# Tail sums in the output bank, transposes in row pairs, and a VectorE share of the position copy in a two-layer attention kernel

## The chip, the cores and the metric

One core of a Trainium2 chip runs the whole program. The metric is the device time of one execution in microseconds: 4910.57 as the median of three runs (4908.94 to 4925.14). Engines are named as in the profile: PE is TensorE's matmuls, PEld its weight loads, DVE VectorE, ACT ScalarE, POOL GpSimd, SP SyncE.

## The reference

The input has 2 batches of 64 x 64 positions with 256 channels. Layer 0 is a windowed attention with a gated MLP. Layer 1 takes the 4096 positions of a batch as a sequence: relative-position attention with 4 heads of 64, then a feed-forward over the chosen half of the tokens. Nearly two thirds of the time is the attention of layer 1:

```python
content_score = jnp.einsum('bshd,bthd->bhst', q + u_bias, k)
pos_score = rel_shift(jnp.einsum('bshd,thd->bhst', q + v_bias, p))
score = (content_score + pos_score) / np.sqrt(D)
attn = jax.nn.softmax(score, axis=-1)
ctx = jnp.einsum('bhst,bthd->bshd', attn, v)
```

rel_shift pads a column in front, reads the rows as one line and cuts it anew, so that row s of the position product is shifted by an amount that depends on s.

## The kernel before

The program runs its phases one after the other: qkv, window and MLP of layer 0, the tables of layer 1, flash_phase (line 1958), and the feed-forward. The change is in flash_phase alone.

flash_phase handles 8 head-and-batch pairs, each in 32 tiles of 128 queries. A tile is worked in QT = 4 quarters of CH = 1024 keys, so there are N = 1024 steps. A step works on several quarters at once, at different stages: n for transposes and output sums, n + 6 (AHEAD) for scores, n + 12 (POS) for the position product. Below, a step's number is this n, and a tile's steps are 0 to 3 by n % 4.

The order on every engine is written out by hand, and each engine is a queue in order: an instruction that waits holds all behind it. One step n has on each queue:

- TensorE (line 2211): turn(n) transposes 8 blocks of the exponentials into t_ps (2189). weigh(n-1) adds hi and lo parts times the values into o_ps (2201, 2205). content(n+6) writes q times k into s_ps after added(n+6) (2171). place(n+12) writes the position product into g_ps, two banks of 512 columns, after ACT has copied quarter n+11 out (2137). content_low(n+6) and the low part of place follow, matmuls on 64 rows in pairs (2179, 2144). The last quarter of a tile has 128 more columns, the tail, in tail_ps.
- ScalarE (2300): copy_g(n+11) copies g_ps to g_sb after the end of TensorE's step n-1 (2285), in a tile's step 0 the tail before it (2284). high_part(n) rounds t_ps to f16 (2291). exponentials(n+2) works on scores in place (2297).
- VectorE (2266): add_max(n+5) adds s_ps to the shifted position scores in s_sb and keeps the maximum (2233), in step 2 of a tile also neg_max (2240). take_output in step 0 copies o_ps out (2252), finish in step 1 divides by the sum (2257 to 2263). low_part(n) subtracts hi from t_ps in two halves (2247); each half's end lets TensorE's next turn overwrite four blocks.
- SP (2098): write_g sends a quarter of g_sb to a table in memory; read_pos reads the quarter three back from it along a skewed pattern, which makes the shift. GpSimd stores the results (2316).

PSUM has eight banks: g_ps 2, tail_ps 1, s_ps 2, t_ps 2, o_ps 1.

Of the kernel before, what the change touches and what calls it, by code (L numbers as in the profile page):

```python
# [22 lines left out]
P = 128  # L23
# [1934 lines left out]
def flash_phase(nc, seq, batches, q_tab, k_tab, v_tab, p_tab, g_tab, identity, ctx_out, ahead):  # L1958
# [9 lines left out]
    POS = 12  # L1968
    W = seq + P
    VW = 2 * HD + 1  # L1970
    sc = 1.0 / (math.sqrt(C) * SCORE_SCALE)

    with ExitStack() as ctx:
# [13 lines left out]
        r_sum = m.sb("r_sum", [P, 2])  # L1987
        o_all = m.sb("o_all", [P, 2, VW])
        o_sum = m.sb("o_sum", [P, 2, HD])
        o_out = m.sb("o_out", [P, 2, HD])  # L1990
        g_ps = m.psum("g_ps", [P, CH])
        tail_ps = m.psum("tail_ps", [P, 512])
        s_ps = m.psum("s_ps", [P, CH])
        t_ps = m.psum("t_ps", [P, 8, P])
        o_ps = m.psum("o_ps", [P, 512])
# [9 lines left out]
        pos_in = [m.sem(f"pos_in{s}") for s in range(RING)]  # L2005
        placed, g_copied = m.sem("placed"), m.sem("g_copied")
        scored, added, maxed, exped = m.sem("scored"), m.sem("added"), m.sem("maxed"), m.sem("exped")
        turned, hi_made, lo_half, weighed = m.sem("turned"), m.sem("hi_made"), m.sem("lo_half"), m.sem("weighed")
        o_copied, o_step, ctx_made = m.sem("o_copied"), m.sem("o_step"), m.sem("ctx_made")
        stored = [m.sem(f"stored{p}") for p in range(2)]  # L2010
        ctx.callback(m.clear_semaphores)
        block = ctx.enter_context(nc.Block())

        def head_of(g):

            return g // batches, g % batches

        @block.sync
        def _(sp):
# [54 lines left out]
            def write_g(n):  # L2074
                t, c = n // QT, n % QT
                wide = CH + (P if c == QT - 1 else 0)
                sp.wait_ge(g_copied, n + 1)
                if n >= 4 * QT:
                    sp.wait_ge(added, n - 4 * QT + 1)
                sp.dma_start(g_tab[t % 4, :, c * CH:c * CH + wide], g_sb[:, c * CH:c * CH + wide]).then_inc(g_out[c], 16)  # L2080
# [15 lines left out]
            for i in range(8, 15):  # L2096
                load_piece(0, i)
            for n in range(N + 3):
                if n < N:
                    write_g(n)  # L2100
                if n >= 3:
                    read_pos(n - 3)
                slot = n - POS
                g, at = slot // per_head + 1, slot % per_head
                if slot >= 0 and at % 7 == 1 and at // 7 < 16 and at > 7 and g < heads:
                    if at // 7 == 1:
                        sp.wait_ge(weighed, per_head * (g - 1))
                    load_piece(g, at // 7 - 1)

        @block.tensor  # L2110
        def _(pe):
            def place(n, low_rows):
# [12 lines left out]
                if n >= 1 and not low_rows:  # L2125
                    pe.wait_ge(g_copied, n)
                here, after = slice(i * P, (i + 1) * P), slice(i * P + 1, (i + 1) * P + 1)

# [5 lines left out]

                def high(to, lo, hi):
                    for q, x0, x1, shift in parts(lo, hi):
                        nc.tensor.matmul(to[:, x0 - lo:x1 - lo], qv_sb[:, g % 2, q], p_sb[:, h % 2, 0, shift + x0:shift + x1],  # L2137
                                         start=(x0 == lo), stop=False, skip_group_check=True)

# [10 lines left out]
                if not low_rows:  # L2150
                    if c == QT - 1:
                        high(tail_ps[:, 0:P], seq, W)
                    high(g_ps[:, 0:512], first, first + 512)
                    high(g_ps[:, 512:CH], first + 512, first + CH)
                else:
                    if c == QT - 1:
                        low(tail_ps[:, 0:P], seq, W, 1)
                    low(g_ps[:, 0:512], first, first + 512, 0)
                    low(g_ps[:, 512:CH], first + 512, first + CH, 1).then_inc(placed, 1)
# [24 lines left out]
            def turn(n):  # L2184
                pe.wait_ge(exped, n + 1)
                for k in range(8):
                    if n >= 1 and k % 4 == 0:
                        pe.wait_ge(lo_half, 2 * n - 1 + k // 4)
                    tr = nc.tensor.transpose(t_ps[:, k, :], s_sb[:, n % RING, k * P:(k + 1) * P], id_sb[:])  # L2189
                tr.then_inc(turned, 1)  # L2190

            def weigh(n):
                t, c = n // QT, n % QT
                g, i = t // tiles, t % tiles
                if i == 0 and c == 0:
                    pe.wait_ge(v_in[g % 2], 32 * (g // 2 + 1))
                if c == 0 and t >= 1:
                    pe.wait_ge(o_copied, t)
                pe.wait_ge(hi_made, n + 1)
# [25 lines left out]
        @block.vector  # L2225
        def _(dve):
            def add_max(n):
                t, c = n // QT, n % QT
# [14 lines left out]
            def low_part(n):  # L2243
                dve.wait_ge(hi_made, n + 1)
                for half in range(2):
                    ks = slice(half * 4, half * 4 + 4)
                    nc.vector.tensor_tensor(lo_sb[:, n % 2, ks], t_ps[:, ks], hi_sb[:, n % 2, ks],  # L2247
                                            ALU.subtract).then_inc(lo_half, 1)

            def take_output(t):  # L2250
                dve.wait_ge(weighed, QT * (t + 1))
                nc.vector.tensor_copy(o_all[:, t % 2], o_ps[:, 0:VW]).then_inc(o_copied, 1)

            def finish(t):
                par = t % 2
                dve.wait_ge(o_copied, t + 1)
                nc.vector.reciprocal(r_sum[:, par:par + 1], o_all[:, par, 2 * HD:VW]).then_inc(o_step, 1)
# [7 lines left out]

            for n in range(1 - AHEAD, N + 2):
                if 0 <= n - 1 + AHEAD < N:
                    add_max(n - 1 + AHEAD)
                if n >= 1 and n % QT == 0:
                    take_output(n // QT - 1)  # L2270
                if n >= 2 and n % QT == 1:
                    finish(n // QT - 1)
                if 0 <= n < N:
                    low_part(n)

        @block.scalar
        def _(act):
            def copy_g(n):
                t, c = n // QT, n % QT
                act.wait_ge(placed, n + 1)  # L2280
                if t >= 1:
                    act.wait_ge(g_out[c], 16 * t)
                if c == QT - 1:
                    nc.scalar.activation(g_sb[:, seq:W], tail_ps[:, 0:P], ACT.Copy)
                nc.scalar.activation(g_sb[:, c * CH:(c + 1) * CH], g_ps[:], ACT.Copy).then_inc(g_copied, 1)  # L2285

            def high_part(n):
                act.wait_ge(turned, n + 1)
                if n >= 2:
                    act.wait_ge(weighed, n - 1)  # L2290
                nc.scalar.activation(hi_sb[:, n % 2], t_ps[:], ACT.Copy).then_inc(hi_made, 1)  # L2291

# [16 lines left out]
        def _(pool):  # L2309
            nc.gpsimd.memset(p_sb[:, :, :, 0:2], 0.0).then_inc(zeros_made, 1)  # L2310
            nc.gpsimd.memset(qv_sb[:, :, seq:seq + 2], 0.0).then_inc(zeros_made, 1)
            nc.gpsimd.memset(qh_sb[:, :, seq:seq + 2], 0.0).then_inc(zeros_made, 1)
            for t in range(n_tiles):
                h, b = head_of(t // tiles)
                pool.wait_ge(ctx_made, t + 1)
                pool.dma_start(ctx_out(b, h, t % tiles), o_out[:, t % 2, :]).then_inc(stored[t % 2], 16)  # L2316
# [133 lines left out]
```

## Time and profile before

| | |
|---|---|
| median of three runs | 4910.57 us |
| the profiled execution | 4914.82 us |
| its span in the trace | 4912.9 us |
| granted TensorE clock, mean | 0.977 |
| busy PE, DVE, ACT, POOL | 4598.8 (94%), 3864.4 (79%), 3970.4 (81%), 661.9 us (13%) |
| the largest groups in flash_phase | low part 1319.6, exponentials 1171.8, transposes 1121.9 (280 ns each), position copy 1051.4, high part 1050.6 us |
| first and last transposes of flash_phase | 1106.5 and 4385.8 us |

The shares are of the whole span; flash_phase fills two thirds of it, and there three engines and the DMA queues are busy most of the time. A busy PE counts a matmul from its start to its modelled end, so matmuls that overlap in the array count once, and the distance from one start to the next tells what a matmul takes of the queue. Waits name the engine that came last.

### The profile page before, as it was taken

The page shows a single profiled execution, that of the slowest core. Times are in us where ns is not written, and L with a number is a line of the kernel's source. Part 1 is how long each engine was busy: PE and PEld are TensorE (multiplying, and loading weights), DVE is VectorE, ACT ScalarE, POOL GpSimd, SP SyncE. Part 2 cuts the span into 40 slices and gives each one's busy share as a digit, 9 for nine tenths or more (in the row PEclk, how much of TensorE's full clock was granted, in tenths as well). Part 3 has the DMA queues.
Part 4 walks back from the last instruction along what each step waited for, and adds up shares of the span by engine and source line. Part 5 has one row for each costly group of instructions (what it writes and reads, how often), then busy time and mean ns, then how long its engine had stood idle before and what let it go on. Part 6 is the DMA issues. An engine that isn't in the chain of part 4 may idle for free. (4 is left out here: it accounts for less than half of the span.)

```text
span 4912.9 us, 111359 instructions
## 1 busy us (share of the span) xinstructions
PE 4598.8 (94%) x42376; PEld 3086.3 (63%) x42376; DVE 3864.4 (79%) x7469; ACT 3970.4 (81%) x5063; POOL 661.9 (13%) x740
## 2 busy tenths in 40 slices
PE   7789797869999999999999999999999999978996
PEld 4467565536666666666666666666666666656674
DVE  7689654848888888888888888888888888867676
ACT  3377543649999999999999999999999999964542
POOL 3255432520000000000000000000000000002120
PEclk9999898979999999999999999999999999989998
DMA  6787433789999999999999999999999999961112
GB/s 185 206 193 178 109 103 124 237 273 335 359 363 342 360 356 347 345 352 357 351 355 358 340 347 360 348 361 359 357 340 352 359 339 341 338 216 43 43 34 69
DMA packets 521306, 1367.50 MB, mean 278 GB/s; under 512 B 54080, under 2 KB 238528, under 8 KB 515968
## 3 DMA queue, kind: packets, MB, share of 16 engines
q1 hardware_dynamic: 494016, 1320.13, 76.9%
q0 software_dynamic: 18112, 32.56, 2.6%
q10 hardware_dynamic: 8704, 8.39, 0.9%
q8 instruction: 309, 5.06, 0.4%
q14 instruction: 165, 1.35, 0.1%
HBM read 707.53 MB, written 653.33 MB: 277 GB/s over the span
## 5 line engine op out<-in xcount | busy, mean ns | idle before, releaser
L2247 DVE TENSOR_TENSOR f_lo<-f_t_ps,f_hi 128x512 f16<-128x512 f32 x2048 | 1319.6, 686 | 362.2 <-ACT f_hi L2291 308.8
L2297 ACT ACTIVATE f_s<-f_s,f_neg_max 128x1024 f32<-128x1024 f32 x1024 | 1171.8, 1144 | 3.1 <-DVE f_neg_max L2240 2.9
L2189 PE MATMUL f_t_ps<-f_id,f_s 128*128 128x128 f32 x8192 | 1121.9, 280 | 9.4 <-DVE f_lo L2247 9.4
L2285 ACT ACTIVATE f_g<-f_g_ps 128x1024 f32<-128x1024 f32 x1024 | 1051.4, 1027 | 90.9 <-PE f_g_ps L2144 49.9
L2189 PEld LDWEIGHTS f_t_ps<-f_id,f_s 128*128 128x128 f32 x8192 | 871.8, 140 | 377.4 <-issue 296.1
L2291 ACT ACTIVATE f_hi<-f_t_ps 128x1024 f16<-128x1024 f32 x1024 | 1050.6, 1026 | 13.2 <-PE f_t_ps L2189 12.4
L2233 DVE CUSTOM_DVE_ANT_0 f_s<-f_s_ps,f_s,f_run_max 128x1024 f32<-128x1024 f32 x768 | 979.9, 1276 | 32.1 <-issue 18.7
L2201 PE MATMUL f_o_ps<-f_v,f_hi 128*128 128x129 f16 x8192 | 651.2, 221 | 0.4 <-ACT f_hi L2291 0.4
L2137 PE MATMUL f_g_ps<-first_p,first_qv 128*128 128x512 f16 (+1 forms) x2240 | 617.8, 365 | 28.6 <-DMA first_p<-p_tab 20.4
L2171 PE MATMUL f_s_ps<-f_k,f_qc 128*128 128x512 f16 x2048 | 611.8, 380 | 26.5 <-DVE f_run_max L2233 25.7
L2201 PEld LDWEIGHTS f_o_ps<-f_v,f_hi 128*128 128x128 f16 x8192 | 563.8, 98 | 12.1 <-ACT f_hi L2291 0.5
L2316 POOL DMA_DIRECT2D ctx<-f_o_out x256 | 138.4, 541 | 3192.5 <-DVE f_o_out L2263 3162.8
L2205 PE MATMUL f_o_ps<-f_v,f_lo 128*128 128x65 f16 x8192 | 416.7, 194 | 0.7 <-DVE f_lo L2247 0.7
L2179 PE MATMUL f_s_ps<-f_k_lo,first_qh 64*128 64x512 f16 x1024 | 397.5, 388 | 0.0
L2179 PE MATMUL f_s_ps<-f_k_lo,f_qc 64*128 64x512 f16 x1024 | 397.0, 388 | 0.0
L2144 PE MATMUL f_g_ps<-first_p,first_qv 64*128 64x512 f16 (+3 forms) x1120 | 388.6, 361 | 0.0
L2144 PE MATMUL f_g_ps<-first_p,first_qh 64*128 64x512 f16 (+3 forms) x1120 | 388.5, 361 | 0.0
L2137 PEld LDWEIGHTS f_g_ps<-first_p,first_qv 128*128 128x128 f16 x2240 | 207.7, 98 | 257.0 <-issue 21.9
L2233 DVE CUSTOM_DVE_ANT_0 f_s<-f_s_ps,f_s 128x1024 f32<-128x1024 f32 x256 | 311.4, 1216 | 54.3 <-DMA f_s<-g_tab 51.1
L2179 PEld LDWEIGHTS f_s_ps<-f_k_lo,f_qc 64*128 64x128 f16 x1024 | 94.6, 92 | 407.8 <-issue 407.8
L2205 PEld LDWEIGHTS f_o_ps<-f_v,f_lo 128*128 128x128 f16 x8192 | 347.6, 98 | 0.9 <-DVE f_lo L2247 0.9
L1601 PE MATMUL ffn_p_ps<-ffn_w,ffn_gt 128*128 128x256 f16 x1536 | 174.8, 276 | 14.5 <-DVE ffn_t L1731 9.2
(230 smaller groups left out, 5819.7 us busy)
## 6 DMA issues: line engine op xcount, KB each, us to landing
f_s<-g_tab SPq DMA_DIRECT2D x1024, 512.0 KB, 6.1
g_tab<-f_g SPq DMA_DIRECT2D x768, 512.0 KB, 4.8
g_tab<-f_g SPq DMA_DIRECT2D x256, 576.0 KB, 4.4
qk_t<-qkv_qk_o SPq DMA_DIRECT2D x32, 512.0 KB
q_tab<-tab_qo SPq DMA_DIRECT2D x16, 1024.0 KB, 5.2
win_q<-qk_t POOLq DMA_DIRECT2D x60, 256.0 KB, 8.3
win_v<-v_strips SPq DMA_DIRECT2D x64, 224.0 KB
v_strips<-qkv_v_o SPq DMA_DIRECT2D x128, 88.0 KB
```

What stands on the lines that cost most here:

```text
L2137: nc.tensor.matmul(to[:, x0 - lo:x1 - lo], qv_sb[:, g % 2, q], p_sb[:, h % 2, 0, shift + x0:shift + x1], start=(x0 == lo), stop=False, ski ...
L2144: mm = nc.tensor.matmul(to[:, x0 - lo:x1 - lo], tile[src, g % 2, q], p_sb[src, h % 2, 1, shift + x0:shift + x1], start=False, stop=True, s ...
L2171: nc.tensor.matmul(s_ps[:, half * 512:(half + 1) * 512], qc_sb[:, g % 2, i * P:(i + 1) * P], k_sb[:, g % 2, first:first + 512], start=True ...
L2179: mm = nc.tensor.matmul(s_ps[:, half * 512:(half + 1) * 512], tile[src, g % 2, i * P:(i + 1) * P], k_lo[src, g % 2, c * 512:(c + 1) * 512] ...
L2189: tr = nc.tensor.transpose(t_ps[:, k, :], s_sb[:, n % RING, k * P:(k + 1) * P], id_sb[:])
L2201: nc.tensor.matmul(o_ps[:, 0:VW], hi_sb[:, n % 2, k, :], v_sb[:, g % 2, c * 8 + k, :], start=(c == 0 and k == 0), stop=False, skip_group_c ...
L2205: mm = nc.tensor.matmul(o_ps[:, HD:VW], lo_sb[:, n % 2, k, :], v_sb[:, g % 2, c * 8 + k, HD:VW], start=False, stop=(c == QT - 1 and k == 7 ...
L2233: nc.vector.tensor_tensor_reduce(out=s_sb[:, n % RING], in0=s_ps[:], in1=s_sb[:, n % RING], scale=1.0, scalar=run_max[:, t % 2, c - 1:c] i ...
L2247: nc.vector.tensor_tensor(lo_sb[:, n % 2, ks], t_ps[:, ks], hi_sb[:, n % 2, ks], ALU.subtract).then_inc(lo_half, 1)
L2285: nc.scalar.activation(g_sb[:, c * CH:(c + 1) * CH], g_ps[:], ACT.Copy).then_inc(g_copied, 1)
L2291: nc.scalar.activation(hi_sb[:, n % 2], t_ps[:], ACT.Copy).then_inc(hi_made, 1)
L2297: nc.scalar.activation(s_sb[:, n % RING], s_sb[:, n % RING], ACT.Exp, bias=neg_max[:, t % 2:t % 2 + 1], scale=sc).then_inc(exped, 1)
```

## The change

The tail's 128 columns of the position product go to o_ps, behind the 129 columns of the output sums, and tail_ps goes. take_output copies both out at once (the first three tails have copies of their own), and GpSimd copies the tail on into g_sb. The bank that this frees goes to t_ps, which now has three banks of 8 blocks of 64 queries. A step's transposes fill two of them, one with the queries 0 to 63, one with 64 to 127, and the turn waits only for the first half of the low part before. Each transpose of 128 columns becomes two of 64, on 64 rows each. ScalarE's high part reads both banks in one instruction, and where they are banks 0 and 2 it waits for both halves of the low part before. ScalarE copies only the first bank of g_ps for each odd quarter; VectorE copies the second, in each even step behind add_max. SP and TensorE wait for it where they need that copy. In a tile's last quarter SP now reads before it writes, and that write also waits for the tail.

```diff
+    LEAD = POS // QT
...
-        o_all = m.sb("o_all", [P, 2, VW])
+        o_all = m.sb("o_all", [P, 2, VW + P])
...
-        tail_ps = m.psum("tail_ps", [P, 512])
         s_ps = m.psum("s_ps", [P, CH])
-        t_ps = m.psum("t_ps", [P, 8, P])
+        t_ps = m.psum("t_ps", [P, 3, 8, HD])
...
+        def helped(n):
+
+            return max(n + 1, 0) // 2
+
+        def bank_of(n, i):
+
+            return (2 * n + i) % 3
+
+        def banks(n):
+
+            return sorted((bank_of(n, 0), bank_of(n, 1)))
+
+        def by_half(tile):
+
+            return tile.rearrange("p k (a q) -> p a k q", a=2)
...
                 sp.wait_ge(g_copied, n + 1)
+                if n % 2:
+                    sp.wait_ge(g_helped, helped(n))
+                if c == QT - 1:
+                    sp.wait_ge(tail_made, t + 1)
                 if n >= 4 * QT:
                     sp.wait_ge(added, n - 4 * QT + 1)
                 sp.dma_start(g_tab[t % 4, :, c * CH:c * CH + wide], g_sb[:, c * CH:c * CH + wide]).then_inc(g_out[c], 16)
...
+                last = n % QT == QT - 1
+                if n >= 3 and last:
+                    read_pos(n - 3)
                 if n < N:
                     write_g(n)
-                if n >= 3:
+                if n >= 3 and not last:
                     read_pos(n - 3)
...
                 if n >= 1 and not low_rows:
                     pe.wait_ge(g_copied, n)
+                    if n % 2 == 0:
+                        pe.wait_ge(g_helped, helped(n - 1))
...
+                def high(to, lo, hi, fresh=True):
                     for q, x0, x1, shift in parts(lo, hi):
                         nc.tensor.matmul(to[:, x0 - lo:x1 - lo], qv_sb[:, g % 2, q], p_sb[:, h % 2, 0, shift + x0:shift + x1],
-                                         start=(x0 == lo), stop=False, skip_group_check=True)
+                                         start=(fresh and x0 == lo), stop=False, skip_group_check=True)
...
                 if not low_rows:
                     if c == QT - 1:
-                        high(tail_ps[:, 0:P], seq, W)
+                        if t >= 1:
+                            pe.wait_ge(o_copied, t)
+                        high(o_ps[:, VW:VW + P], seq, W, fresh=t < LEAD)
                     high(g_ps[:, 0:512], first, first + 512)
                     high(g_ps[:, 512:CH], first + 512, first + CH)
                 else:
                     if c == QT - 1:
-                        low(tail_ps[:, 0:P], seq, W, 1)
+                        low(o_ps[:, VW:VW + P], seq, W, 1)
                     low(g_ps[:, 0:512], first, first + 512, 0)
                     low(g_ps[:, 512:CH], first + 512, first + CH, 1).then_inc(placed, 1)
...
             def turn(n):
                 pe.wait_ge(exped, n + 1)
+                if n >= 1:
+                    pe.wait_ge(lo_half, 2 * n - 1)
                 for k in range(8):
-                    if n >= 1 and k % 4 == 0:
-                        pe.wait_ge(lo_half, 2 * n - 1 + k // 4)
-                    tr = nc.tensor.transpose(t_ps[:, k, :], s_sb[:, n % RING, k * P:(k + 1) * P], id_sb[:])
+                    for half, bank in enumerate(banks(n)):
+                        src = slice(half * HD, (half + 1) * HD)
+                        tr = nc.tensor.transpose(t_ps[:, bank, k], s_sb[src, n % RING, k * P:(k + 1) * P], id_sb[src, src])
                 tr.then_inc(turned, 1)
...
-                if c == 0 and t >= 1:
-                    pe.wait_ge(o_copied, t)
+                if c == 0:
+                    pe.wait_ge(o_copied, LEAD + t)
                 pe.wait_ge(hi_made, n + 1)
...
+            def copy_second_bank(n):
+                t, c = n // QT, n % QT
+                dve.wait_ge(placed, n + 1)
+                if t >= 1:
+                    dve.wait_ge(g_out[c], 16 * t)
+                nc.vector.tensor_copy(g_sb[:, c * CH + CH // 2:(c + 1) * CH], g_ps[:, CH // 2:CH]).then_inc(g_helped, 1)
...
             def low_part(n):
                 dve.wait_ge(hi_made, n + 1)
-                for half in range(2):
-                    ks = slice(half * 4, half * 4 + 4)
-                    nc.vector.tensor_tensor(lo_sb[:, n % 2, ks], t_ps[:, ks], hi_sb[:, n % 2, ks],
-                                            ALU.subtract).then_inc(lo_half, 1)
+                for i in range(2):
+                    bank = bank_of(n, i)
+                    half = banks(n).index(bank)
+                    nc.vector.tensor_tensor(by_half(lo_sb[:, n % 2])[:, half], t_ps[:, bank],
+                                            by_half(hi_sb[:, n % 2])[:, half], ALU.subtract).then_inc(lo_half, 1)
+
+            def take_first_tail(j):
+                dve.wait_ge(placed, QT * (j + 1))
+                if j >= 2:
+                    dve.wait_ge(tail_made, j - 1)
+                nc.vector.tensor_copy(o_all[:, (j + LEAD) % 2, VW:VW + P], o_ps[:, VW:VW + P]).then_inc(o_copied, 1)
...
             def take_output(t):
                 dve.wait_ge(weighed, QT * (t + 1))
-                nc.vector.tensor_copy(o_all[:, t % 2], o_ps[:, 0:VW]).then_inc(o_copied, 1)
+                dve.wait_ge(tail_made, min(t + LEAD - 1, n_tiles))
+                wide = VW + P if t + LEAD < n_tiles else VW
+                nc.vector.tensor_copy(o_all[:, t % 2, 0:wide], o_ps[:, 0:wide]).then_inc(o_copied, 1)
 
             def finish(t):
                 par = t % 2
-                dve.wait_ge(o_copied, t + 1)
+                dve.wait_ge(o_copied, LEAD + t + 1)
                 nc.vector.reciprocal(r_sum[:, par:par + 1], o_all[:, par, 2 * HD:VW]).then_inc(o_step, 1)
...
-            for n in range(1 - AHEAD, N + 2):
+            for n in range(1 - POS, N + 2):
+                if n <= 0 and n % QT == 0:
+                    take_first_tail((n + POS) // QT - 1)
                 if 0 <= n - 1 + AHEAD < N:
                     add_max(n - 1 + AHEAD)
+                if n % 2 == 0 and n - 1 + POS < N:
+                    copy_second_bank(n - 1 + POS)
                 if n >= 1 and n % QT == 0:
                     take_output(n // QT - 1)
...
-                if c == QT - 1:
-                    nc.scalar.activation(g_sb[:, seq:W], tail_ps[:, 0:P], ACT.Copy)
-                nc.scalar.activation(g_sb[:, c * CH:(c + 1) * CH], g_ps[:], ACT.Copy).then_inc(g_copied, 1)
+                mine = CH // 2 if n % 2 else CH
+                nc.scalar.activation(g_sb[:, c * CH:c * CH + mine], g_ps[:, 0:mine], ACT.Copy).then_inc(g_copied, 1)
 
             def high_part(n):
                 act.wait_ge(turned, n + 1)
                 if n >= 2:
                     act.wait_ge(weighed, n - 1)
-                nc.scalar.activation(hi_sb[:, n % 2], t_ps[:], ACT.Copy).then_inc(hi_made, 1)
+                first, second = banks(n)
+                if n >= 1 and second - first == 2:
+                    act.wait_ge(lo_half, 2 * n)
+                nc.scalar.activation(by_half(hi_sb[:, n % 2]), t_ps[:, first:second + 1:second - first], ACT.Copy
+                                     ).then_inc(hi_made, 1)
...
+            def tail(j):
+                pool.wait_ge(o_copied, j + 1)
+                if j >= 1:
+                    pool.wait_ge(g_out[QT - 1], 16 * j)
+                nc.gpsimd.tensor_copy(g_sb[:, seq:W], o_all[:, (j + LEAD) % 2, VW:VW + P]).then_inc(tail_made, 1)
+
+            for j in range(LEAD):
+                tail(j)
             for t in range(n_tiles):
                 h, b = head_of(t // tiles)
+                if t + LEAD < n_tiles:
+                    tail(t + LEAD)
                 pool.wait_ge(ctx_made, t + 1)
                 pool.dma_start(ctx_out(b, h, t % tiles), o_out[:, t % 2, :]).then_inc(stored[t % 2], 16)
```

## Rows read from the trace of the kernel before

**Rows 1.** Windows view: stretch, length, busy us of each engine, PE clock, DMA share, GB/s.
```profile
1300.00:1550.00 250.00, 249.70 (x2575) 165.53 (x2574) 212.32 (x415) 242.94 (x256) 10.80 (x20) 1.00 0.98 356
```

**Rows 2.** Waits, 1106 to 4351 us: engine line, releaser, us in total, times, longest.
```profile
DVE f_lo L2247 <- ACT f_hi L2291: 300.6, 503, 1.4
ACT f_g L2284 <- PE f_g_ps L2144: 55.0, 253, 1.9
DVE f_s L2233 <- DMA f_s<-g_tab: 9.1, 13, 1.8
```

**Rows 3.** Timeline, one step: start, length, engine, line, operation, output<-inputs, count, idle before.
```profile
1698.92 1.28 DVE L2233 CUSTOM_DVE_ANT_0 f_s<-f_s_ps,f_s,f_run_max 128x1024 f32<-128x1024 f32 x1
...
1700.12 0.16 DVE L2257 RECIPROCAL f_r_sum<-f_o_all 128x1 f32<-128x1 f32 x1
...
1701.77 1.09 PE L2189 MATMUL f_t_ps<-f_id,f_s 128*128 128x128 f32 x8
1701.88 1.03 ACT L2285 ACTIVATE f_g<-f_g_ps 128x1024 f32<-128x1024 f32 x1
1702.01 1.27 DVE L2233 CUSTOM_DVE_ANT_0 f_s<-f_s_ps,f_s,f_run_max 128x1024 f32<-128x1024 f32 x1
...
1702.89 1.02 ACT L2291 ACTIVATE f_hi<-f_t_ps 128x1024 f16<-128x1024 f32 x1
...
1703.33 0.15 DVE L2240 TENSOR_SCALAR f_neg_max<-f_run_max 128x1 f32<-128x1 f32 x1
...
1703.41 0.59 PE L2171 MATMUL f_s_ps<-f_k,f_qc 128*128 128x512 f16 x2
...
1703.84 0.60 PE L2137 MATMUL f_g_ps<-first_p,first_qv 128*128 128x256 f16 x3
1703.95 1.29 DVE L2247 TENSOR_TENSOR f_lo<-f_t_ps,f_hi 128x512 f16<-128x512 f32 x2 [0.47 <-ACT f_hi L2291]
...
1704.38 0.39 PE L2179 MATMUL f_s_ps<-f_k_lo,f_qc 64*128 64x512 f16 x1
1704.38 0.39 PE L2179 MATMUL f_s_ps<-f_k_lo,first_qh 64*128 64x512 f16 x1
...
1705.03 1.02 ACT L2285 ACTIVATE f_g<-f_g_ps 128x1024 f32<-128x1024 f32 x1
1705.16 1.22 DVE L2233 CUSTOM_DVE_ANT_0 f_s<-f_s_ps,f_s 128x1024 f32<-128x1024 f32 x1
```

**Rows 4.** Timeline, the next step and the start of the first step of a tile.
```profile
1704.91 1.09 PE L2189 MATMUL f_t_ps<-f_id,f_s 128*128 128x128 f32 x8
...
1708.17 1.09 PE L2189 MATMUL f_t_ps<-f_id,f_s 128*128 128x128 f32 x8
1708.28 0.28 ACT L2284 ACTIVATE f_g<-f_tail_ps 128x128 f32<-128x128 f32 x1 [0.18 <-PE f_g_ps L2144]
...
1708.45 1.02 ACT L2285 ACTIVATE f_g<-f_g_ps 128x1024 f32<-128x1024 f32 x1
...
1709.36 1.03 ACT L2291 ACTIVATE f_hi<-f_t_ps 128x1024 f16<-128x1024 f32 x1
```

**Rows 5.** Timeline, before the first transposes, where TensorE waits for VectorE.
```profile
1098.38 1.28 DVE L2233 CUSTOM_DVE_ANT_0 f_s<-f_s_ps,f_s,f_run_max 128x1024 f32<-128x1024 f32 x1 [2.53 <-PE f_s_ps L2179]
...
1099.73 1.03 PE L2171 MATMUL f_s_ps<-f_k,f_qc 128*128 128x512 f16 x2 [0.96 <-DVE f_run_max L2233]
```

**Rows 6.** Groups by form: 512-column PSUM copies of other stages; busy us, mean ns, idle.
```profile
L935 DVE COPY mlp_ct<-mlp_t_ps 128x512 f32<-128x512 f32 x16 | 10.9, 682 | 18.5 <-PE mlp_t_ps L792 18.5
...
L885 ACT ACTIVATE mlp_ct<-mlp_t_ps 128x512 f32<-128x512 f32 x16 | 9.6, 597 | 37.9 <-PE mlp_t_ps L792 37.9
```

**Rows 7.** Timeline, the drain: two turns that follow each other.
```profile
4381.92 1.16 PE L2189 MATMUL f_t_ps<-f_id,f_s 128*128 128x128 f32 x8 [1.22 <-DVE f_lo L2247]
...
4385.01 1.16 PE L2189 MATMUL f_t_ps<-f_id,f_s 128*128 128x128 f32 x8 [1.21 <-DVE f_lo L2247]
```

**Rows 8.** Tile f_s, 1550 to 1630 us, where a head's tables are loaded: landings.
```profile
DMA to landing us min/median/max: 4.9/6.4/8.7
```

More of the change, by code:

```diff
@@ L2006, in flash_phase @@
         placed, g_copied = m.sem("placed"), m.sem("g_copied")
+        g_helped = m.sem("g_helped")
         scored, added, maxed, exped = m.sem("scored"), m.sem("added"), m.sem("maxed"), m.sem("exped")
@@ L2009, in flash_phase @@
         o_copied, o_step, ctx_made = m.sem("o_copied"), m.sem("o_step"), m.sem("ctx_made")
+        tail_made = m.sem("tail_made")
         stored = [m.sem(f"stored{p}") for p in range(2)]
@@ L2133, in parts @@
                             if x1 > x0]
-                def high(to, lo, hi):
+                def high(to, lo, hi, fresh=True):
                     for q, x0, x1, shift in parts(lo, hi):
                         nc.tensor.matmul(to[:, x0 - lo:x1 - lo], qv_sb[:, g % 2, q], p_sb[:, h % 2, 0, shift + x0:shift + x1],
-                                         start=(x0 == lo), stop=False, skip_group_check=True)
+                                         start=(fresh and x0 == lo), stop=False, skip_group_check=True)
                 def low(to, lo, hi, half):
```

## The prediction

> **What bounds the kernel now.** I read the page's slices first: slices 9 to 35 are one stage, flash_phase, where PE, ACT and DMA all show nines, so the shares decide nothing. The windows view says the same in numbers [rows 1]: in 250 us PE is busy 249.7, ACT 242.9, DVE 212.3, DMA 98%. Then the waits [rows 2]: VectorE waits for ScalarE's high part (300.6 us in all), ScalarE waits for TensorE at the tail copy (55.0), VectorE for a landing only 9.1. What ends last must be read from one step of the timeline [rows 3]. I use these names: A is the start of VectorE's score sum, C of ScalarE's product copy, H of its high part, L of VectorE's low part. P is the end of TensorE's step (its low place matmuls).
>
> TensorE's turn starts at 1701.77 and at 1704.91, 3.14 us apart, with nothing between them but its own queue. The step with the tail matmuls takes 3.26 (1704.91 to 1708.17) [rows 3, 4]. A tile (four steps) is 3 x 3.15 + 3.26 = 12.71 us. The other engines lean on that: H at 1702.89 comes when the eight transposes end (1701.77 + 1.09), 1.01 after C. Where the tail copy has made ScalarE late, H follows C by 0.91 alone (1708.45 to 1709.36) [rows 4]: 0.91 is what ScalarE itself needs. So TensorE's queue is the bound, and ScalarE is not.
>
> Close behind lies a loop over two steps, with its price in rows 3: A to the content matmuls 1.40 (1702.01 to 1703.41), content to place 0.43 (1703.84), place to the low content 0.54 (1704.38), that to the next C 0.65 (1705.03), C to H 1.01, H to L 1.06 (1702.89 to 1703.95), L to A 1.21 (1703.95 to 1705.16). The sum is 6.30 for two steps, 3.15 a step. Two of its terms are TensorE's own lateness. Where TensorE is idle the content starts 1.35 after A (1098.38 to 1099.73) [rows 5]; and C to H can be 0.91. The loop can thus run at 1.35 + 0.43 + 0.54 + 0.65 + 0.91 + 1.06 + 1.21 = 6.15.
>
> **The change part by part.**
>
> Paired transposes. Eight matmuls of 128 columns become sixteen of 64 on half the rows each, in pairs. Pairs on different row halves start together here: both low content matmuls stand at 1704.38 [rows 3]. Eight transposes span 1.09 and the last of them 0.28 (the table's mean), so (1.09 - 0.28)/7 = 0.115 each and 0.92 of the queue; half the columns in concurrent pairs gives an estimate of 0.45 to 0.5. Bounds: 0.45, and 0.92 if only one of a pair runs at a time. TensorE's step falls from 3.15 to some 2.7, below the loop. It is no longer the bound, and 0.45 a step is all taken from its slack.
>
> *From the skill.* The trace has content to place 0.43 but place to low content 0.54 for the same 1024 columns: 0.1 more where the row tiling changes. The Trainium skill, TensorEngine Tiling (Array Packing), Key Properties, says a change of tiling mode drains the engine; the trace agrees. The turn now joins the low place matmuls in one mode and the drain moves behind it, so the count stays and the sum is the same. The Trainium skill, TensorE: Matmul & The Clock Gate, LDWEIGHTS, counts a weight load by its columns, whatever the rows: the sixteen loads still have 128 columns, and by it the turn may stay at about 0.9. That is my third rival.
>
> The third bank of t_ps. Turn n now waits for the first half of low part n-1 only. In steady state nobody waited there, so nothing. In the drain (the last 11 or 12 steps, no place work) the loop turn, high, low, turn is 3.09 a step (4381.92 to 4385.01) [rows 7]. It loses about 0.5 of transposes: -0.55 x 11 = -6 us.
>
> ScalarE's half copy. On even steps its copy is 512 elements, 0.597 instead of 1.027 [rows 6]. That is 0.43 less, but in the even step. The loop above passes through ScalarE on every second step only; there are two such loops, one through the even copies and one through the odd. The saving lies in the one that has slack. Its own time falls to about 2.9 and 2.5 a step.
>
> Tail. ScalarE's tail copy goes; it delayed the main copy in one step of four (1708.28 to 1708.45 [rows 4]), and TensorE's queue was the longer there. TensorE's extra 0.11 for tail matmuls stays, but in the last step of a tile, whose place feeds the loop with slack. VectorE's take_output gets 128 columns more (estimate 0.13, in even steps) and GpSimd a small copy; both hide in the same slack: VectorE's queue work is 212.3/250 x 12.71 = 10.8 a tile [rows 1], plus two copies at 0.60 and 0.13 it is 12.1.
>
> The second-bank copy, the part that costs. A VectorE copy of 512 fp32 from PSUM takes 0.682 [rows 6]. It stands in even steps behind add_max, and TensorE's place of that same step (the first write into g_ps) waits for it, with content_low, the low place matmuls and the next turn queued behind that wait. The next VectorE operation can start 1.20 after A (1698.92 to 1700.12) [rows 3]. So in the first step of a tile the copy ends at A + 1.88, and with the 0.07 from VectorE's end to TensorE's start [rows 5] the place starts at A + 1.95. It would have started at 1.35 + 0.43 = 1.78: +0.17. In the third step neg_max comes first: it starts 1.32 after A (1703.33) and lasts 0.15. An operation of VectorE can start 0.08 before the one ahead ends, as the score sum does behind the low part (1.29 long, 1.21 to the next start). So the copy starts at A + 1.39 and ends at 2.07, and the place starts at A + 2.15: +0.37. Bounds of each: 0.08 less if a queued copy delivers in its 0.60 start-to-start time, 0.08 more if it starts only when the operation ahead has ended.
>
> Sum. The two even-step loops are 6.15 + 0.17 = 6.32 and 6.15 + 0.37 = 6.52, 12.84 a tile, against 12.71: +0.13. Rounding of the terms alone is worth 0.05 either way, the two bounds 0.16. Over 253 tiles (1024 steps less the drain): +33 us, less 6: +27. The profiled execution took 4914.8 (span 4912.9, 1.9 around it), 4.2 above the median of 4910.6. 4914.8 + 27 = 4942; put on the median, **4938**.
>
> SP's queue. Odd writes now wait for the VectorE copy, 1.2 us later (A + 2.08 against C + 1.02, or A + 0.9); the write of the tail's quarter waits for take_output and GpSimd, some 1.5 later. The read behind an odd write feeds a score sum three steps on. It had 9.5 - 0.9 - 0.4 = 8.2 us and now has 7.1. Landings in the busy stretch of a head's loads are 4.9 to 8.7, median 6.4 [rows 8], so most still arrive. I cost it at nothing; rival two is where it isn't.
>
> **The rivals.**
>
> First, faster: the copy costs no one. If the place is not held (VectorE's copy is done by A + 1.78), the loop is 6.15 x 2 = 12.30, and the time falls by 0.41 x 253 + 6 = 110 us, to 4801; half of the two gates gives 4870. For it: VectorE has spare time, and the operations overlap by 0.08 in the rows. Against: 0.68 behind 1.20 is past 1.78 whatever the overlap. Only a much quicker copy or a delayed score sum elsewhere would do it. Chance 0.24.
>
> Second, slower: the reads arrive late. It is decided at 7.1 us after issue. In the head's loading stretch (half the steps) perhaps one read in four passes it, by 1 us: 1024/8 x 1 = 128 at most; a third of that, 40 on top of 27, is the likelier size: 4980. For: DMA is 98% busy. Against: only 9.1 us of waits for landings now, though with 8.2 us of room. Chance 0.14.
>
> Third, slower: the pairs don't overlap. Then the turn stays 0.92, C to H is 1.01 again, +0.2 a tile, +50 us: 4988. Against: the row pairs of 1704.38. Chance 0.10. If each small transpose cost as much as a large one and none overlapped, TensorE's step would be 3.15 - 0.92 + 1.84 = 4.07 and the time some 5800; 0.02.
>
> Fourth, no change: the terms are right but the loop is 0.1 a tile shorter than I add: 4911. It lies inside the bounds; chance 0.16.
>
> **How the numbers follow.** A measurement of this kernel can tell 0.3%, 15 us, from no change. My forecast has 0.34, nearly all of it above 4925; with 0.26 for rivals two and three the slower side has 0.58. The fourth case and the forecast's lower edge give 0.18 within 15 us, the first rival 0.24 below. Range: from half the gates (4870) to both slow rivals' single prices (4990) and a little over: 4862 to 5005.
>
> **What would show it.** In the profile after: transposes 64 columns wide in pairs, eight pairs in about 0.45; TensorE idle some 0.3 to 0.5 a step, part of it before the place matmuls of even steps with VectorE's copy as the releaser; steps of uneven length in twos, 12.84 a tile; VectorE idle before the low part in odd steps only, released by the high part. Wrong if even place matmuls don't wait for the copy, if VectorE is found idle before its score sums on a landing, or if the turn still lasts 0.9.

## The result

The changed kernel takes 5002.24 us (median of 4, 4992.45 to 5004.45) against 4914.89 beside it (4908.94 to 4925.14). The ratio is 1.0172, 95% interval 1.0148 to 1.0195: slower by some 87 us. The forecast was slower by 27. The time lies inside the stated range (4862 to 5005), but the size was off by a factor of three.

The page of the changed kernel, section 5 (line, engine, operation, tiles, count | busy us, mean ns | idle before, releaser):

```profile
L2335 ACT ACTIVATE f_g<-f_g_ps 128x1024 f32<-128x1024 f32 (+1 forms) x1024 | 830.4, 811 | 509.8 <-PE f_g_ps L2171 478.2
L2200 PE MATMUL f_s_ps<-f_k,f_qc 128*128 128x512 f16 x2048 | 618.5, 384 | 175.5 <-DVE f_run_max L2271 174.2
L2164 PE MATMUL f_g_ps<-first_p,first_qv 128*128 128x512 f16 (+1 forms) x2240 | 616.1, 363 | 144.1 <-DVE f_g L2263 96.3
L2220 PE MATMUL f_t_ps<-f_id,f_s 64*128 64x64 f32 x16384 | 693.5, 224 | 9.8 <-DVE f_lo L2286 5.0
L2263 DVE COPY f_g<-f_g_ps 128x512 f32<-128x512 f32 x512 | 352.6, 689 | 48.5 <-PE f_g_ps L2171 31.2
```

ScalarE's copy is 221 us shorter than before, and ScalarE now waits 510 us in front of it (91 before), nearly all for TensorE's place matmuls. TensorE is idle 175 us in front of content, waiting for score sums (26.5 before), and 144 us in front of place (28.6 before), 96 of them for VectorE's copy (L2263). The transposes cost 693 us instead of 1122. TensorE and ScalarE have less to do, VectorE more. The windows view of the changed kernel, columns as in rows 1, shows that every engine has room, VectorE the least:

```profile
1300.00:1550.00 250.00, 227.76 (x3080) 138.22 (x3080) 224.52 (x433) 210.39 (x227) 15.78 (x38) 1.00 0.97 345
```

Yet the whole is slower: this is a chain, not a load.

The chain in the timeline of the changed kernel, first a tile's step 0, then step 2 (start, length, engine, line, operation, idle before):

```profile
1442.09 0.60 ACT L2335 ACTIVATE f_g<-f_g_ps 128x512 f32<-128x512 f32 x1
1442.40 1.28 DVE L2271 CUSTOM_DVE_ANT_0 f_s<-f_s_ps,f_s,f_run_max 128x1024 f32<-128x1024 f32 x1
...
1443.60 0.68 DVE L2263 COPY f_g<-f_g_ps 128x512 f32<-128x512 f32 x1
...
1444.43 0.59 PE L2164 MATMUL f_g_ps<-first_p,first_qv 128*128 128x512 f16 x2
...
1445.61 1.02 ACT L2335 ACTIVATE f_g<-f_g_ps 128x1024 f32<-128x1024 f32 x1 [0.77 <-PE f_g_ps L2171]
...
1446.53 1.02 ACT L2344 ACTIVATE f_hi<-f_t_ps 128x1024 f16<-128x1024 f32 x1
...
1447.58 1.29 DVE L2286 TENSOR_TENSOR f_lo<-f_t_ps,f_hi 128x512 f16<-128x512 f32 x2
...
1448.78 1.27 DVE L2271 CUSTOM_DVE_ANT_0 f_s<-f_s_ps,f_s,f_run_max 128x1024 f32<-128x1024 f32 x1
...
1450.10 0.15 DVE L2278 TENSOR_SCALAR f_neg_max<-f_run_max 128x1 f32<-128x1 f32 x1
...
1450.18 0.69 DVE L2263 COPY f_g<-f_g_ps 128x512 f32<-128x512 f32 x1
...
1451.02 0.59 PE L2164 MATMUL f_g_ps<-first_p,first_qv 128*128 128x512 f16 x2 [0.29 <-DVE f_g L2263]
...
1452.19 1.02 ACT L2335 ACTIVATE f_g<-f_g_ps 128x1024 f32<-128x1024 f32 x1 [0.75 <-PE f_g_ps L2171]
...
1453.11 1.02 ACT L2344 ACTIVATE f_hi<-f_t_ps 128x1024 f16<-128x1024 f32 x1
```

Follow it with the letters of the prediction. A = 1442.40; the copy starts at A + 1.20 and ends at 1444.28; place starts at 1444.43, A + 2.03. C of the next step is 1445.61 (place + 1.18), H is C + 0.92, L is H + 1.05, and the next even A is 1448.78, L + 1.20: 6.38 us for two steps. In step 2 neg_max is first, place starts at 1451.02 = A + 2.24, C is place + 1.17, H is C + 0.92. ScalarE idles 0.77 and 0.75 before the full copies of odd steps. In the kernel before H followed the end of the transposes [rows 3]; now it follows ScalarE's own copy.

Between the end of VectorE's copy and the start of place lie 0.15 us. TensorE has two semaphores to wait for there, ScalarE's and VectorE's. The trace shows a wait instruction of its own (line 2153) in front of the weight load in every even step, 0.051 us long. It starts 0.04 after the copy's end, and the weight load starts 0.12 after that end:

```profile
L2153 PEldq EVENT_SEMAPHORE  x511: 51/51/51, 1064.2 to 4440.5; - x171
1450.99 0.13 PEld L2164 LDWEIGHTS f_g_ps<-first_p,first_qv 128*128 128x128 f16 x2 [0.75 <-issue]
```

To compare kernels I took the start of each of the 1024 score sums from each trace, and from them the length of a tile (four steps). Undisturbed tiles repeat to 0.01 us; this most frequent length is the quiet tile. The mean over all 255 tiles is longer, since some are held up. 1 us of a tile's mean is 255 us. Each ratio is to runs of the kernel before made beside that kernel, with medians from 4913.8 to 4919.4.

| kernel | median us | ratio to before (95%) | quiet tile | mean tile |
|---|---|---|---|---|
| before | 4914.9 | | 12.71 | 12.84 |
| after | 5002.2 | 1.0172 (1.0148 to 1.0195) | 12.98 | 13.23 |
| e1_no_share | 4860.6 | 0.988 (0.986 to 0.9901) | 12.33 | 12.65 |
| e2_share_alone | 5032.5 | 1.0234 (1.0215 to 1.0252) | 13.18 | 13.32 |
| e3_late_wait | 4929.7 | 1.0025 (1.0012 to 1.0039) | 12.51 | 12.90 |
| e4_whole_turns | 4912.6 | 0.9993 (0.9981 to 1.0005) | 12.70 | 12.84 |
| e5_split_high | 4792.9 | 0.9741 (0.9725 to 0.9757) | 11.70 | 12.45 |
| e6_old_order | 4891.1 | 0.9939 (0.9922 to 0.9956) | 12.33 | 12.75 |
| e7_copy_before_bias | 4904.1 | 0.9976 (0.9964 to 0.9988) | 12.40 | 12.85 |
| e8_small_loads | 4978.5 | 1.0124 (1.0107 to 1.0141) | 12.98 | 13.11 |
| e9_three_more | 4988.4 | 1.015 (1.0129 to 1.0171) | 12.98 | 13.14 |
| e10_split_small_loads | 4694.2 | 0.9551 (0.9528 to 0.9573) | 11.70 | 12.00 |

The span grew by 89.4 us (4912.9 to 5002.3). From the same starts: 253 tiles x 0.27 = 68 is the quiet tile. The sum of what the tiles exceed it (without the first three) grew from 29 to 63, so 34. The first score sum comes 6 earlier, the part after the last is 3 shorter, and some 4 go in the first and last tiles. Most of the 6 is not the change's: the first place matmul of flash_phase, behind phases that no kernel here changes, starts at 1064.7 before and 1059.2 after, and between 1059.1 and 1067.5 in the other runs.

### The profile page after: what moved, and what is told of

Same layout as the page of the kernel before. It is cut to its first block and busy times, and to the rows that moved or that the text cites. A ratio compares the mean times of both kernels' runs of the same rounds, so it can differ in the third digit from the quotient of the medians.

```text
span 5002.3 us, 130304 instructions
## 1 busy us (share of the span) xinstructions
PE 4425.2 (88%) x50568; PEld 2802.6 (56%) x50568; DVE 4145.6 (83%) x7984; ACT 3654.7 (73%) x4807; POOL 736.5 (15%) x996
## 5 line engine op out<-in xcount | busy, mean ns | idle before, releaser
L2335 ACT ACTIVATE f_g<-f_g_ps 128x1024 f32<-128x1024 f32 (+1 forms) x1024 | 830.4, 811 | 509.8 <-PE f_g_ps L2171 478.2
L2220 PEld LDWEIGHTS f_t_ps<-f_id,f_s 64*128 64x128 f32 x16384 | 642.0, 139 | 235.9 <-issue 184.3
L2220 PE MATMUL f_t_ps<-f_id,f_s 64*128 64x64 f32 x16384 | 693.5, 224 | 9.8 <-DVE f_lo L2286 5.0
L2232 PE MATMUL f_o_ps<-f_v,f_hi 128*128 128x129 f16 x8192 | 664.4, 223 | 0.0
L2232 PEld LDWEIGHTS f_o_ps<-f_v,f_hi 128*128 128x128 f16 x8192 | 482.4, 98 | 69.3
L2164 PEld LDWEIGHTS f_g_ps<-first_p,first_qv 128*128 128x128 f16 x2240 | 173.5, 97 | 487.9 <-issue 373.1
L2371 POOL COPY f_g<-f_o_all 128x128 f32<-128x128 f32 x256 | 75.1, 293 | 2454.6 <-DVE f_o_all L2299 2411.2
L2263 DVE COPY f_g<-f_g_ps 128x512 f32<-128x512 f32 x512 | 352.6, 689 | 48.5 <-PE f_g_ps L2171 31.2
```

Source lines behind the costliest of these rows:

```text
L2220: tr = nc.tensor.transpose(t_ps[:, bank, k], s_sb[src, n % RING, k * P:(k + 1) * P], id_sb[src, src])
L2232: nc.tensor.matmul(o_ps[:, 0:VW], hi_sb[:, n % 2, k, :], v_sb[:, g % 2, c * 8 + k, :], start=(c == 0 and k == 0), stop=False, skip_group_c ...
L2335: nc.scalar.activation(g_sb[:, c * CH:c * CH + mine], g_ps[:, 0:mine], ACT.Copy).then_inc(g_copied, 1)
```

## The experiments

**The share taken out.** ScalarE copies all of g_ps again; tail, third bank and pairs stay.

```diff
-                mine = CH // 2 if n % 2 else CH
+                mine = CH
-                if n % 2 == 0 and n - 1 + POS < N:
-                    copy_second_bank(n - 1 + POS)
```

(and the two waits on g_helped go)

> The changed kernel with ScalarE copying all of g_ps again; tail in o_ps and paired transposes stay. Theory one (in even steps the place matmuls are held until VectorE's copy has ended; read from the trace after as 2.03 and 2.24 us behind the score sum's start where 1.78 would be free): both even-step loops fall to about 6.13 us, a tile from 12.98 to about 12.26 to 12.30, 253 tiles, so about 4820 to 4830 us. Rival (the loss is the tail's detour through GpSimd or the pairs): the time stays above 4915. Late landings: the sum of the tiles' excess over their median, 63 us after and 29 before, falls back to about 30 if VectorE's late copies cause it, stays at 60 if the tail does.

Measured: 4860.6, faster than both kernels. The loss lies in the share: without it the rest of the change gains 1.2%. The quiet tile is 12.33, as the loop without the hold wants it. Its timeline shows the loop in one piece:

```profile
1132.06 1.03 ACT L2329 ACTIVATE f_g<-f_g_ps 128x1024 f32<-128x1024 f32 x1
1132.18 1.27 DVE L2267 CUSTOM_DVE_ANT_0 f_s<-f_s_ps,f_s,f_run_max 128x1024 f32<-128x1024 f32 x1
...
1133.52 0.60 PE L2196 MATMUL f_s_ps<-f_k,f_qc 128*128 128x512 f16 x2 [0.17 <-DVE f_run_max L2267]
...
1133.96 0.60 PE L2160 MATMUL f_g_ps<-first_p,first_qv 128*128 128x512 f16 x3
...
1135.15 1.02 ACT L2329 ACTIVATE f_g<-f_g_ps 128x1024 f32<-128x1024 f32 x1
...
1136.07 1.02 ACT L2338 ACTIVATE f_hi<-f_t_ps 128x1024 f16<-128x1024 f32 x1
...
1137.12 1.29 DVE L2282 TENSOR_TENSOR f_lo<-f_t_ps,f_hi 128x512 f16<-128x512 f32 x2
...
1138.32 1.28 DVE L2267 CUSTOM_DVE_ANT_0 f_s<-f_s_ps,f_s,f_run_max 128x1024 f32<-128x1024 f32 x1
```

Content follows A by 1.34 and place follows A by 1.78, not 2.03; then 1.19, 0.92, 1.05, 1.20. A to A is 6.14 for two steps. But the time is 35 above the forecast of this run: the excess over the quiet tile did not fall to 30, it is 79. So neither side of its last sentence held. Faster steps are held up more. What holds them is e6, e8 and e10's question.

**The share alone**, on the kernel before.

> The kernel before with VectorE's share of the copy alone; transposes of 128 columns, tail_ps and the order of reads and writes as before. Theory one: the loop through even steps carries the hold and, as the transposes are slow, 0.1 us more from copy to high part: 6.48 and 6.69, 13.17 a tile against 12.71, +117 us, and some excess on top: 5030 to 5060 us. Rival (the share costs nothing by itself, only with the rest of the change): 4900 to 4920.

Measured: 5032.5, quiet tile 13.18 against the 13.17 expected. The share costs 117 us by itself. Step 2 of a tile in its timeline:

```profile
1132.13 1.28 DVE L2245 CUSTOM_DVE_ANT_0 f_s<-f_s_ps,f_s,f_run_max 128x1024 f32<-128x1024 f32 x1
...
1133.53 0.69 DVE L2237 COPY f_g<-f_g_ps 128x512 f32<-128x512 f32 x1
...
1134.37 0.60 PE L2142 MATMUL f_g_ps<-first_p,first_qv 128*128 128x512 f16 x2 [0.24 <-DVE f_g L2237]
...
1135.54 1.02 ACT L2300 ACTIVATE f_g<-f_g_ps 128x1024 f32<-128x1024 f32 x1 [0.47 <-PE f_g_ps L2149]
...
1136.56 1.02 ACT L2306 ACTIVATE f_hi<-f_t_ps 128x1024 f16<-128x1024 f32 x1
```

Place starts at A + 2.24 again, 0.15 after the copy's end; and with whole transposes H is C + 1.02, no longer 0.92.

**The wait moved behind the first bank.**

```diff
                     high(g_ps[:, 0:512], first, first + 512)
+                    if n >= 1 and n % 2 == 0:
+                        pe.wait_ge(g_helped, helped(n - 1))
                     high(g_ps[:, 512:CH], first + 512, first + CH)
```

> The changed kernel with TensorE's wait for VectorE's copy moved behind the first bank's place matmul (that bank is ScalarE's). Theory one: the hold shrinks to 0.03 in step 0 and 0.24 in step 2, a tile 12.26 + 0.27 = 12.53, about 4890 us if the excess over the median tile stays near 60 us (the writes go out as late as in the changed kernel). Rival (VectorE's own queue is what is too long): no change, 5000 us.

Measured: quiet tile 12.51 (12.53 expected), 0.47 less than after. It is the hold and not VectorE's queue that binds. The time, 4929.7, is 40 above the forecast: the mean tile is 0.39 above the quiet one.

This run also tells what the 0.15 us behind the copy are. TensorE now waits for VectorE's copy alone at that place, and no separate wait instruction stands there. The copy is the same and ends at 1128.76, and the weight load starts at 1128.80:

```profile
1128.07 0.69 DVE L2263 COPY f_g<-f_g_ps 128x512 f32<-128x512 f32 x1
...
1128.80 0.16 PEld L2162 LDWEIGHTS f_g_ps<-first_p,first_qv 128*128 128x128 f16 x2 [0.27 <-DVE f_g L2263]
```

In nearly all even steps of this run and of e7_copy_before_bias the load starts 0.05 after the copy's end, against 0.12 in the changed kernel. So 0.07 of the 0.15 go with the second wait, not with the copy.

**Whole transposes**, on e1_no_share, with the three banks kept (four blocks to a bank).

```diff
-                    for half, bank in enumerate(banks(n)):
-                        src = slice(half * HD, (half + 1) * HD)
-                        tr = nc.tensor.transpose(t_ps[:, bank, k], s_sb[src, ...], id_sb[src, src])
+                    tr = nc.tensor.transpose(t_ps[:, banks(n)[k // 4], k % 4], s_sb[:, ...], id_sb[:])
```

> As e1_no_share, but with transposes of 128 columns on all 128 rows again (four blocks to a bank of t_ps, three banks in turn). Theory (the pairs take about 0.45 us out of TensorE's queue and that is what frees a step): TensorE is the bound again, 12.6 to 12.7 a tile, about 4900 to 4915 us. Rival (the pairs change nothing, the tail or the third bank does): as e1_no_share, about 4825.

Measured: 4912.6, quiet tile 12.70: the kernel before, to 0.01. TensorE is the bound again. So the pairs are the whole gain of e1_no_share, 52 us; the tail's move and the third bank make room for them, and with whole transposes bring nothing.

**The copy ahead of neg_max**, on e3_late_wait.

> As e3_late_wait, with VectorE's copy ahead of neg_max in step 2. Theory one: the hold of step 2 falls from 2.24 to about 2.05 as in step 0, the undisturbed tile from 12.51 to about 12.36, some 35 us less than e3_late_wait: about 4890 us. Rival (the copy's place behind neg_max does not matter, or VectorE's own queue binds at 12.3 to 12.5): within 10 us of e3_late_wait, 4920 to 4930.

Measured: 4904.1, quiet tile 12.40, 0.11 less (0.15 expected). The time is between the 4890 of the theory and the 4920 of the rival. The order of the copy and neg_max is worth 26 us here.

**The high part in two instructions**, on e1_no_share.

```diff
+                for i in range(2):
+                    bank = bank_of(n, i)
+                    half = banks(n).index(bank)
+                    nc.scalar.activation(by_half(hi_sb[:, n % 2])[:, half], t_ps[:, bank], ACT.Copy).then_inc(hi_made, 1)
...
-                dve.wait_ge(hi_made, n + 1)
                 for i in range(2):
+                    dve.wait_ge(hi_made, 2 * n + 1 + i)
```

> As e1_no_share, and ScalarE's high part is two instructions, a bank each, so that VectorE's low part starts after the first. Theory (the two-step loop copy, high, low, score sum is the bound of e1_no_share): high to low falls from 1.05 to about 0.65, the loop to some 5.75, then ScalarE's own 2.93 a step or VectorE binds: 11.7 to 11.8 a tile where nothing disturbs it, 4720 us if the excess stays at 79 us. Rival (memory traffic is the next bound: a quiet tile would want 4.26 MB in 11.75 us, 363 GB/s): the median tile falls, the excess over it grows by as much, 4800 to 4860 us.

Measured: 4792.9, 2.6% faster than before and the best of the kernels that compute the whole result. The quiet tile is 11.70, as the theory had it; the excess grew, as the rival had it: the mean is 0.75 above. The time lies between the two forecasts, 73 above the theory's and 7 below the rival's. From its timeline, a full step of ScalarE:

```profile
1131.92 1.13 ACT L2329 ACTIVATE f_g<-f_g_ps 128x1024 f32<-128x1024 f32 x1
1132.82 1.20 ACT L2338 ACTIVATE f_hi<-f_t_ps 128x512 f16<-128x512 f32 x2
...
1133.56 1.29 DVE L2282 TENSOR_TENSOR f_lo<-f_t_ps,f_hi 128x512 f16<-128x512 f32 x2
1133.78 1.28 ACT L2344 ACTIVATE f_s<-f_s,f_neg_max 128x1024 f32<-128x1024 f32 x1
...
1134.82 1.15 ACT L2329 ACTIVATE f_g<-f_g_ps 128x1024 f32<-128x1024 f32 x1
```

H to L is 0.74 (about 0.65 expected), not 1.05. ScalarE is now full: 0.90 + 0.96 + 1.04 = 2.90 a step.

**SP's old order**, on e1_no_share: in a tile's last quarter write, then read.

> As e1_no_share, with SP's order of before in a tile's last quarter (write, then read). Median tile 12.33 in any case. Theory (the late tail holds SP): the read now stands behind the write that waits for the tail, lands some 1.5 us later, and the excess grows above e1_no_share's 79 us: 4880 to 4920. Rival (the excess is traffic in the stretches in which a head's tables are loaded, whatever the order): 4855 to 4865.

Measured: 4891.1, 30 more than e1_no_share, with the quiet tile unchanged at 12.33. The tail's late write does hold the reads queued behind it, and the change's order of read before write hides some of that.

**Small table loads**, on the changed kernel and on e5_split_high: from the fourth head on only 64 columns of each table are loaded, so the scores of these heads come from stale tables. The two kernels serve to tell what the loads cost, and their results are not those of the reference.

> The changed kernel with the table loads of the heads from the fourth on cut to 64 columns (their scores are then computed from old tables; the work of every engine stays). Theory (besides the longer tile, the excess of 63 us is landings that come late under these loads, plus a gap of VectorE's own in every fourth tile): in the heads during which small loads run, only the regular 0.35 us in every fourth tile stays, some 2.8 us a head instead of 8 to 9: 4965 to 4975 us. Rival (late landings come from the order and lateness of the writes alone): 4995 to 5005 us.

> As e5_split_high, with the table loads from the fourth head on cut to 64 columns (scores from old tables; each engine's work stays). Theory (what keeps e5_split_high above its quiet tile of 11.70 is memory traffic while a head's tables are loaded): the heads with small loads run at 11.7 to 11.8 a tile, some 20 us less in each of five heads, 4690 to 4710 us. Rival (a quiet tile at 362 GB/s is itself too much for the queues): less than 40 us gained, 4755 to 4790 us.

Measured: 4978.5 and 4694.2. In the five heads during which small loads run, the mean tile of e8 is 13.06: the quiet 12.98 and 0.35 in eight tiles of 32, nothing else. In e10 it is 11.75 to 11.82, near the quiet 11.70, where e5 has 12.3 to 12.8. The windows view of e10, heads with small loads:

```profile
2600.00:3000.00 400.00, 394.67 (x5559) 261.44 (x5557) 366.38 (x715) 398.32 (x545) 28.32 (x68) 1.00 0.99 367
```

The queues carry 367 GB/s there, more than e5 reached in the same stretch (363), and almost nothing is late: in the five heads VectorE is idle before its score sums for 1 to 4 us a head, in e5 for 22 to 38. A constant rate is not what delays a score sum; the table loads are. Whether it is their place in SP's queue or their burst on the memory, these runs do not separate. The gain of e10, 99 us, is what the loads of five heads still cost e5.

**Three memsets more.** The excess of the changed kernel has a regular part, 0.35 us in every fourth tile, in all heads. In its timeline there VectorE's copy starts 0.28 late and nothing releases it:

```profile
1541.28 0.15 DVE L2278 TENSOR_SCALAR f_neg_max<-f_run_max 128x1 f32<-128x1 f32 x1
...
1541.71 0.69 DVE L2263 COPY f_g<-f_g_ps 128x512 f32<-128x512 f32 x1 [0.28 <-issue]
...
1542.55 0.59 PE L2164 MATMUL f_g_ps<-first_p,first_qv 128*128 128x512 f16 x2 [0.64 <-DVE f_g L2263]
```

The waits view of the changed kernel from 1106 to 4400 us has 61 of these:

```profile
DVE f_g L2263 <- issue: 17.0, 61, 0.3
```

> The changed kernel with three one-column memsets more on VectorE in the last step of each tile, where it waits about 1 us for the high part anyway. Theory (the 0.35 us in every fourth tile is a gap of 0.28 us in VectorE's instruction stream that comes after a fixed number of instructions and happens to fall ahead of the second-bank copy of step 2): its place now drifts from tile to tile, the regular pattern goes, and since three of four steps have room for it on VectorE, 10 to 20 us of time go too: 4982 to 4994 us. Rival (the gap belongs to what that tile computes or moves): the pattern stays at every fourth tile and the time at 5000 to 5006 us.

Measured: 4988.4. The same row of e9 for the same stretch:

```profile
DVE f_g L2264 <- issue: 0.6, 2, 0.3
```

The pattern is gone and with it 14 us of the median, although VectorE does more; the mean tile of the trace fell by 0.09. So the gap goes with the position in VectorE's instruction stream, not with the data. What makes it is not shown; that it is the fetching of instructions would be a guess.

## Why the prediction was right or wrong

- TensorE's queue is the bound before, the two-step loop next: right. e4 puts the kernel back to 12.70 by the transposes alone, and the loop without the hold runs at 6.14 (6.15 predicted).
- Pairs: right. From the turn's start to the first weigh matmul it is 0.58 to 0.65 in steady state, the drain at the change of tiling included (0.45 to 0.5 and 0.1 predicted). TensorE's gain is slack in the changed kernel, and real once the hold is gone.
- ScalarE's saving falls in the even step and is worth nothing: right. ScalarE idles 0.77 before the odd copy.
- The hold: right in mechanism, **mis-sized**. The copy starts where I put it, A + 1.20 and A + 1.40. But I took 0.07 from the end of VectorE's operation to TensorE's start, as from score sum to content [rows 5], where TensorE waits for one semaphore. In front of place it waits for two, and it is 0.15 in both steps and in e2; e3 puts 0.07 of that down to the second wait. So the holds are 0.25 and 0.46, not 0.17 and 0.37, and the tile is 12.98, not 12.84. The difference between 0.07 and 0.15 is small; on a sum of 0.13 it doubles it: 253 x 0.14 = 35 us. This is the first failing step. The bound of 0.08 either way held it by luck, as it was given for the start of the copy and not for this hand-over.
- "I cost it at nothing" for SP's queue: **wrong**, but small in this kernel. With the regular gap (61 x 0.35 = 21) taken off, the excess is 42 against 29: 13 us. e6 and e8 show both halves of the mechanism, the late write ahead of the read and the table loads. I read 9.1 us of waits for landings [rows 2], but VectorE has more idle time before its score sums in the same view, with no releaser named. The first line is from before, the second from the changed kernel (1106 to 4400 us); in e8 nothing of it is left in the heads with small loads:

```profile
DVE f_s L2233 <- issue: 18.7, 30, 1.5
DVE f_s L2271 <- issue: 35.6, 50, 2.4
```

  The room was wrong too. From a read's issue to its score sum I counted 8.2 us, and 7.1 behind every odd write. The medians before are 7.9 to 8.3; in the changed kernel they are 10.2, 8.3, 7.3 and 8.1 for the quarters 0 to 3 of a tile. Only the reads of quarter 2 lost room, and those of quarter 0 gained it, as SP now reads before it writes there. That is one reason why rival two was smaller than its price. The median landing from 1550 to 1630 us, 7.8 against 6.4 [rows 8], proves little, as only 8 of the 24 reads there have a recorded landing; over the whole phase the medians of the four quarters are 5.7 to 6.4, before 6.0 to 6.1.
- The gap of 0.28 in every fourth tile: not in the prediction at all, 21 us. I put new work at the one place where VectorE has no time to lose, and counted it as always ready.
- The drain, -6 us: right in mechanism, **too large**. Turns of the changed kernel's drain, and the windows (columns as in rows 1) in which the first and the last of them lie:

```profile
4464.28 0.71 PE L2220 MATMUL f_t_ps<-f_id,f_s 64*128 64x64 f32 x16 [1.11 <-DVE f_lo L2286]
4466.92 0.71 PE L2220 MATMUL f_t_ps<-f_id,f_s 64*128 64x64 f32 x16 [1.11 <-DVE f_lo L2286]
...
4472.61 1.12 PE L2220 MATMUL f_t_ps<-f_id,f_s 64*128 64x64 f32 x16 [0.51 <-DVE f_lo L2286]
4462.00:4466.00 4.00, 2.71 (x60) 2.35 (x55) 2.70 (x6) 3.15 (x4) 0.00 (x0) 1.00 0.03 8
4471.00:4475.00 4.00, 3.49 (x47) 3.22 (x44) 1.47 (x3) 2.80 (x3) 0.33 (x1) 0.50 0.03 8
```

  At the full clock a step is 2.64, before 3.09 [rows 7], so the 0.45 of the transposes does come off. But three of the last eleven steps are longer even at the full clock (3.33, 2.89 and 2.88). Behind turns that each began with 1.11 us of idle time, the granted clock then fell to 0.50, the level of 1.2 GHz, and the last two steps are 3.05; before, it stayed at 1.00. The eleven steps take 31.0 us against 34.0: 3 us saved, and 3.8 in e8, where the clock held.
- Sum: +33 became 68, the late landings and the gap added 34, the ends gave back some 13 instead of 6. Of these 13, 3 are the drain, some 4 lie in the first and last tiles, and the other 6 are mostly the earlier start of the phase, which differs from execution to execution: in these two profiled executions it hides some 6 us of the loss by luck.
- The first rival (a copy that costs no one) is excluded: each even place waits. The third (pairs don't overlap) is excluded by e4 against e1. The second was real as a mechanism and smaller than its price. The fourth (no change) is excluded by the interval of the ratio.

## What to carry to other kernels

Look for the loop over two steps before sharing an engine's work out by turns. The helped step may be the one with slack; the helper's step, where another queue waits for the helper's result in order, carries the price. Where a forecast is a small difference of two near-equal chains, every hand-over between engines must be read from a place with the same waits: one more semaphore can be one more instruction. And a gap in an instruction stream counts as soon as its engine is on the chain. Once the chain is shortened by the cheaper means (here the high part in two instructions, 68 us), look at the bursts in the transfer queue next.

## What the runs showed of the hardware

- From the end of VectorE's 512-column copy to TensorE's next weight load: 0.05 us where TensorE waits for that copy alone (e3, e7), 0.12 where it waits for two semaphores and a wait instruction of 0.051 us stands in front of the load (the changed kernel, e2, e8, e9). The matmul starts 0.15 after the copy's end there, and 0.07 after the end of a score sum, with one wait.
- Sixteen transposes of 64 columns in row pairs take 0.65 to 0.72 us from first start to last end at the full clock. Coming from 1.11 us of idle time they take 0.71, and 1.12 only at a granted clock of 0.50. Eight whole ones take 1.09 behind other matmuls and 1.16 from a wait, both at the full clock.
- VectorE's stream had a gap of 0.28 us at a fixed place every fourth tile. With three small instructions more in each tile it was gone from there, and the median was 14 us lower.
